# Edges in 128 partitions instead of 125, and a new order of gathers in a graph network kernel

## What was changed

The edges are laid out as 128 partitions of 784. Partition 0 holds only 432 of them; its other 352 places are empty, get chunk number 31, sort keys at the end, and rows behind the record table. Each load of keys or attributes is made of two: partitions 1 to 127, and partition 0. A scatter has 128 rows, and there are 784 of them. The one-hot degree count takes 14 columns a step, not 16. The store of the third sorted list is issued behind the loads of the first three blocks, and the key gathers follow the list gathers of blocks 0 to 2.

```diff
-EP = 125
-EC = E // EP
+EP = P
+EC = 784
+EF = E - (EP - 1) * EC
...
-KP = 16
+KP = 14
...
-        attr_v = t["edge_attr_64"].rearrange("(p j) d -> p j d", p=EP)
+        attr_0 = t["edge_attr_64"][0:EF, :].rearrange("(p j) d -> p j d", p=1)
+        attr_v = t["edge_attr_64"][EF:E, :].rearrange("(p j) d -> p j d", p=EP - 1)
...
-            sp.dma_start(key_i[0], t["dst"].rearrange("(p j) -> p j", p=EP)).then_inc(S["keys"], 16)
-            sp.dma_start(key_i[1], t["src"].rearrange("(p j) -> p j", p=EP)).then_inc(S["keys"], 16)
+            for l, name in enumerate(("dst", "src")):
+                sp.dma_start(key_i[l][1:EP, :], t[name][EF:E].rearrange("(p j) -> p j", p=EP - 1)).then_inc(S["keys"], 16)
+                sp.dma_start(key_i[l][0:1, 0:EF], t[name][0:EF].rearrange("(p j) -> p j", p=1)).then_inc(S["keys"], 16)
...
-            sp.wait_ge(S["sorted"], 3)
-            sp.dma_start(keyd.rearrange("(p x) -> p x", p=P), SBL[l_at]).then_inc(S["lnd"], 16)
...
-            for q in range(2):
-                sp.wait_ge(S[f"scat{q}"], SG * 16 * GT)
...
             for b in range(3):
                 load_block(heads0, Group(0, b), own0v)
+            sp.wait_ge(S["sorted"], 3)
+            sp.dma_start(keyd.rearrange("(p x) -> p x", p=P), SBL[l_at]).then_inc(S["lnd"], 16)
+            for q in range(2):
+                sp.wait_ge(S[f"scat{q}"], SG * 16 * GT)
...
-                hold(S[f"attr{q}"], (i + 1) * 16, i * 4 + 2 * q + 1)
+                hold(S[f"attr{q}"], (i + 1) * 32, i * 4 + 2 * q + 1)
...
-            gather(heads0, NB0, tab[0], lambda a: after(gp, S["av"], a.g - 3))
+
+            def taken0(a):
+
+                if isinstance(a.g, int) and a.g == 3:
+                    held[0] += 3
+                    gather_keys()
+                    held[0] -= 3
+                after(gp, S["av"], a.g - 3)
+            gather(heads0, NB0, tab[0], taken0)
...
-                nc.scalar.dma_start(recst[:, q, :, 0:D], attr_v[:, c, :]).then_inc(S[f"attr{q}"], 16)
+                nc.scalar.dma_start(recst[1:EP, q, :, 0:D], attr_v[:, c, :]).then_inc(S[f"attr{q}"], 16)
+                nc.scalar.dma_start(recst[0:1, q, :, 0:D], attr_0[:, bass.ds((j * 2 + q) * GT, GT), :]).then_inc(S[f"attr{q}"], 16)
```

More of the change, by code:

```diff
@@ L33 @@
 assert NG % 4 == 2 and NG <= P
+assert 0 < EF <= EC and EC % (2 * GT) == 0 and EF % (2 * GT) == 0 and EC % 28 == 0
 NG0 = 2 * NG
@@ L92, in sem @@
             return ctx.enter_context(nc.semaphore(name))
-        rec = nc.dram_tensor("rec_dram", (P * NT, REC), F).ap()
-        recv = rec.rearrange("(p t) f -> p t f", p=P)
+        rec = nc.dram_tensor("rec_dram", (P * NT + EC - EF, REC), F).ap()
+        recv = rec[0:P * NT, :].rearrange("(p t) f -> p t f", p=P)
         lin = nc.dram_tensor("lin_dram", (2, P * SWL), F).ap()
@@ L681, in _, with gather_keys @@
                 gp.indirect_dma_start(ps[:, l, :], None, tabl[:, :], row_of(nfi[:, l:l + 1])).then_inc(S["psg"], 16)
[L683 to L688, removed]
+            def gather_keys():
+                held_for(S["idx"], 1)
+                held_for(S["mtd"], 2 * 16)
+                held_for(S["lnd"], 3 * 16)
+                for k in range(NKB):
+                    n = P if k < NKB - 1 else LASTP
+                    gp.indirect_dma_start(TK[0:n, k * TE:(k + 1) * TE], None, windows, row_of(place[0:n, k:k + 1].bitcast(U))).then_inc(S["tkg"], 16)
             def gather(hd, n, table, taken):
@@ L767, in _, with stage @@
             act.wait_ge(S["rows"], 1)
-            def stage(i, q, first):
+            def stage(i, q, j):
                 c = bass.ds((i * 2 + q) * GT, GT)
-                if not first:
-                    act.wait_ge(S[f"scat{q}"], i * 16 * GT)
-                nc.scalar.dma_start(recst[:, q, :, 0:D], attr_v[:, c, :]).then_inc(S[f"attr{q}"], 16)
+                after(act, S[f"scat{q}"], i * 16 * GT)
+                nc.scalar.dma_start(recst[1:EP, q, :, 0:D], attr_v[:, c, :]).then_inc(S[f"attr{q}"], 16)
+                nc.scalar.dma_start(recst[0:1, q, :, 0:D], attr_0[:, bass.ds((j * 2 + q) * GT, GT), :]).then_inc(S[f"attr{q}"], 16)
                 nc.scalar.copy(recst[:, q, :, D:D + 1], lof[0][:, c].unsqueeze(2)).then_inc(S["recst"], 1)
                 nc.scalar.copy(rowst[:, q, :], rowidx[:, c]).then_inc(S["recst"], 1)
-            pairs(act, SG, stage)
+            full = EF // (2 * GT)
+            for q in range(2):
+                stage(0, q, 0)
+            with act.Fori(1, full) as i:
+                for q in range(2):
+                    stage(i, q, i)
+            with act.Fori(full, SG) as i:
+                for q in range(2):
+                    stage(i, q, i - full)
             for q in range(2):
@@ L894, in _ @@
             V.memset(vdum[:, 0:1], 0.0).then_inc(S["ev"], 1)
-            v.wait_ge(S["keys"], 32)
+            for l in range(2):
+                link(V.memset(cols(l)[0:1, EF:EC], 0.0))
+            v.wait_ge(S["keys"], 64)
             for l in range(2):
@@ L901, in _ @@
                 link(V.tensor_copy(bkf[l], key_i[l]))
+                link(V.memset(bkf[l][0:1, EF:EC], 31.0))
             link(V.memset(slot[0], 0.0))
@@ L937, in _ @@
                 link(V.scalar_tensor_tensor(slot[l], pos[0], float(NT), pos[1], ALU.mult, ALU.add))
-                V.tensor_copy(rowidx[:], slot[l]).then_inc(S["rows"], 1)
+                link(V.tensor_copy(rowidx[:], slot[l]))
+                v.wait_ge(S["pix"], 2)
+                V.tensor_scalar(rowidx[0:1, EF:EC], ramp_i[0:1, 0:EC - EF], float(P * NT), None, ALU.add).then_inc(S["rows"], 1)
             v.wait_ge(S["lin"], 1)
@@ L1138, in _ @@
                 link(V.scalar_tensor_tensor(SBL[0][0:EP, 0:EC], idf[l], 4096.0, idf[1 - l], ALU.mult, ALU.add))
+                link(V.memset(SBL[0][0:1, EF:EC], float(KEYEND)))
                 fill = SBL[0][:, EC:EC + NC * RK].rearrange("p (c m) -> p c m", m=RK)
@@ L1209, in _ @@
             link(V.scalar_tensor_tensor(keys, keys, 128.0, lof[0], ALU.mult, ALU.add))
-            V.scalar_tensor_tensor(keys, keys, 128.0, lof[1], ALU.mult, ALU.add).then_inc(S["cb"], 1)
+            link(V.scalar_tensor_tensor(keys, keys, 128.0, lof[1], ALU.mult, ALU.add))
+            V.memset(SBL[0][0:1, EF:EC], float(NC << 19)).then_inc(S["cb"], 1)
             v.wait_ge(S["cb"], 1)
```

## The program it belongs to

```python
edge_index = jnp.stack([src, dst]); edge_index_t = jnp.stack([src, dst], axis=1)
h = relu(layernorm(x)); x = x + L0(h, edge_index_t, ...)             # attention on edges taken both ways
h = relu(layernorm(x)); x = x + L1(h, edge_attr_64, ..., edge_index) # two layers of means, with the sum of h_r
h = relu(layernorm(x)); x = x + L2(h, src, dst, ...)                 # mean of messages
h = relu(layernorm(x)); x = x + L3(h, edge_index, ...)               # attention with 8 heads
# in L1: nbr_r = segment_sum(h_r, dst) * inv_deg   with h_r = edge_attr_64 (100000, 64)
# in L0: gl = ngl[src]; gr = ngr[dst]; score = (att * leaky_relu(gl + gr)).sum(-1); softmax over src; weighted sum of gr
```

## Baseline

| what | value |
|---|---|
| profiled execution: its own time, span | 6548.51 us, 6546.8 us |
| GpSimd (POOL) busy | 4069.3 us, 62% of the span |
| VectorE (DVE) busy | 4595.7 us, 70% |
| TensorE (PE), ScalarE (ACT) busy | 2701.1 us, 1291.2 us |
| record scatters, first and last start | 188.2 us, 1552.9 us |
| third sort done, first key gather, first list gather | 1604.3 us, 1627.2 us, 1638.5 us |
| VectorE waits for the key gathers | 35.3 us, once |
| VectorE waits for list gathers of the first attention | 188.9 us in 54 waits |

### Profiler output for the unedited kernel

The page is one execution under the profiler, slowest core; times in us unless marked ns, Lnnn a source line. Parts: engine busy times, 40 slices in busy tenths (PEclk is TensorE's granted clock), DMA queues, the critical chain, the costliest instruction groups (busy, mean ns, idle before and its releaser), DMA issues.

```text
span 6546.8 us, 58514 instructions
## 1 busy us (share of the span) xinstructions
PE 2701.1 (41%) x13440; PEld 1828.1 (28%) x13441; DVE 4595.7 (70%) x7056; ACT 1291.2 (20%) x4514; POOL 4069.3 (62%) x3976
## 2 busy tenths in 40 slices
PE   1667010100222222222222224367676377777755
PEld 0452000000222222222222223255454133333324
DVE  7885888886788888888888888232323367777655
ACT  0000000000111111111111110100000377777741
POOL 0777777777777777777777777300000777777740
PEclk6555555555555555555555555577875688888875
DMA  8112122211222222222222222053542123222220
GB/s 333 37 39 46 41 47 43 66 41 44 61 66 69 65 67 65 70 69 62 67 68 68 64 67 70 17 190 105 159 152 64 41 83 84 84 82 78 84 92 17
DMA packets 414116, 502.29 MB, mean 77 GB/s; under 512 B 230946, under 2 KB 266852, under 8 KB 406478
## 3 DMA queue, kind: packets, MB, share of 16 engines
q1 hardware_dynamic: 143018, 305.08, 13.8%
q0 software_dynamic: 131216, 133.88, 10.3%
q10 hardware_dynamic: 139668, 61.27, 3.4%
HBM read 295.34 MB, written 203.72 MB: 76 GB/s over the span
## 4 chain that ended last, share of the span: by engine, by line
POOL 58%; issue 21%; PE 9%; DVE 7%; DMA 5%; ACT 0%; POOLq 0%; DVEq 0%; SPq 0%; ACTq 0%
POOL arena L698 41%; POOL rec_dram L659 13%; PE acc L1826 3%; DMA oh<-mt_dram 2%; PE acc L1649 2%; POOL pdum L653 1%; DMA V<-in_edge_attr_dram 1%; PE acc L1651 1%; PE acc L1810 1%; POOL own_dram L677 1%; DVE arena L1448 1%; POOL arena L717 1%; DMA rec_dram<-V,rowst 1%; PE pt L1639 0%; PE acc L1777 0%
## 5 line engine op out<-in xcount | busy, mean ns | idle before, releaser
L698 POOL DMA_INDIRECT arena<-tab_dram,jst x2688 | 2787.2, 1037 | 806.7 <-issue 806.6
L659 POOL DMA_INDIRECT rec_dram<-V,rowst x800 | 1019.5, 1274 | 258.4 <-issue 254.9
L653 POOL TENSOR_TENSOR pdum<-pdum 128x1 f32<-128x1 f32 x302 | 92.7, 307 | 1202.8 <-DVE arena L1476 867.9
L1284 DVE TENSOR_TENSOR OHX<-iotab,OHX 128x1024 bf16<-128x1024 bf16 x544 | 665.8, 1224 | 74.2 <-DVE OHX L1284 33.8
L1769 PE MATMUL pw<-OHX 128*128 128x128 bf16 x1088 | 140.7, 311 | 843.5 <-DVE OHX L1284 843.5
L1769 PE MATMUL pt<-OHX 128*128 128x128 bf16 x1088 | 140.7, 311 | 832.6 <-DVE OHX L1284 832.6
L1777 PE MATMUL acc<-OHX,oh 128*128 128x64 f32 x1952 | 430.9, 422 | 21.9 <-DVE oh L1292 21.9
L839 ACT ACTIVATE arena<-arena,ew 128x64 f32<-128x64 f32 x1792 | 433.4, 333 | 32.9 <-PE acc L1850 32.9
L839 ACT ACTIVATE OHX<-arena,ew 128x64 f32<-128x64 f32 x1792 | 433.3, 333 | 2.9
L1777 PEld LDWEIGHTS acc<-OHX,oh 128*128 128x128 f32 x1952 | 420.7, 332 | 36.5 <-issue 36.5
L1722 PE MATMUL acc<-ident,oh 128*128 128x128 f32 x336 | 82.7, 428 | 819.5 <-DVE vdum L1102 819.5
(11 more groups left out here) (492 smaller groups left out, 6473.3 us busy)
## 6 DMA issues: line engine op xcount, KB each, us to landing
oh<-mt_dram SPq DMA_DIRECT2D x90, 512.0 KB, 3.6
arena<-tab_dram,jst POOLq DMA_INDIRECT x2688, 2.5
rec_dram<-V SPq DMA_DIRECT2D x2, 17568.0 KB, 68.6
OHX<-rec_dram SPq DMA_DIRECT2D x122, 288.0 KB, 3.6
mt_dram<-oh ACTq DMA_DIRECT2D x272, 128.0 KB, 1.7
oh<-mt_dram SPq DMA_DIRECT2D x75, 416.0 KB, 4.0
rows_dram<-V SPq DMA_DIRECT2D x28, 1056.0 KB, 3.9
rows_dram<-arena SPq DMA_DIRECT2D x28, 1056.0 KB, 4.3
```

Source lines behind the costliest of these rows:

```text
L653: nc.gpsimd.tensor_tensor(pdum[:, 1:2], pdum[:, 0:1], pdum[:, 0:1], ALU.add).then_inc(S["pd"], 1)
L659: gp.indirect_dma_start(rec[:, :], bass.IndirectOffsetOnAxis(ap=rowst[:, q, k:k + 1], axis=0), recst[:, q, k, :], None).then_inc(S[f"scat{ ...
L698: gp.indirect_dma_start(hd.G[:, a.r, j, :], None, table[:, :], row_of(jst[:, a.r, j:j + 1])).then_inc(S[f"{x}g{a.r}"], 16)
L1284: V.tensor_tensor(o[:, c.q], iotab[:].unsqueeze(1).to_broadcast([P, GT, P]), lo[:, bass.ds(c.u * GT, GT)].unsqueeze(2).to_broadcast([P, GT ...
```

## Forecast, written ahead of the run

The prediction took GpSimd to bound the stretch that the change touches. From 6548 us, +490 for the scatter stage, +25 for key loads and +20 for a buffer wait made +535 less a few: 7070 us, range 6840 to 7360.

## On the chip

The edit cost 5.6% of the run time.

The changed kernel takes 6914.27 us (median of 8 runs, 6908.61 to 6920.7) against 6549.48 us for the kernel before on the same chip: a ratio of 1.0557, 95% interval 1.0546 to 1.0569. The profiled execution has a span of 6911.6 us, 364.8 us more than before.

The account below looks back on a forecast made before the run.

Parts of the forecast that it names:

- The load of 127 partitions runs on one DMA engine: Attribute load: 127 is prime, so one engine carries it, 1016 x 17.9 = 18.2 us a load.
- The price of the scatter stage: Record scatters: 49 pairs of groups at 38 us, 1862 us against about 1370, so +490 us.
- Two loads beside each other on that engine: Attribute loads of both buffers on the same engine: two loads take 36.4 us per pair of groups.
- The later start: Key loads of 0.8 MB also go by one engine ahead of x: +25 us.
- The scatters' saving: Record scatters: 784 at 1.13 instead of 1.27 us save 110 us, sixteen fewer save 25.
- The new order: Gathers moved ahead, behind the scatters, leave block 4 waiting for a buffer: about 20 us back.
- The way to the other side: Attribute load spread as before, landing in about 5 us, so only savings count: 6433 us; chance of faster 0.13.

## Looking back

### Why the prediction was right, and where its sum was off

The forecast was 7070 us, within 6840 to 7360, from a sum of some +535 us. The kernel became 364.8 us slower, 6914.27 us, and the main cause is one load. After the change 127 partitions of edge attributes are loaded by one transfer, which by itself landed in 16.6 us, and in 17.1 with the small load of partition 0 behind it, against 5.2 us for 125 partitions before. Each group of eight scatters needs such a load, and takes only 12 to 14 us itself, so the load sets the pace: 98 groups of 16.8 us make 1647 us where 100 groups of 13.6 us made 1365. With that load divided into 112 and 15 partitions, and nothing else touched, the kernel took 6490 us instead of 6914. With the load of the kernel before divided into 113 and 12 partitions, nothing else touched, that kernel went from 6553 to 6816 us. Neither the layout, nor the order, nor the number of loads does it; 127 and 113, both prime, do.

Point by point:

- **The load of 127 partitions runs on one DMA engine.** Predicted, as 127 is prime, from the landing time of 125 partitions, which fitted five engines. Held by its times: from the issue of the large part to the landing of all parts it was 5.2 us with 125 partitions in one load, 17.1 with 127 and 1, 15.8 with 113 and 12, and 3.4 to 3.5 with 112, 15 and 1. The traces list no engine by number; that it is one is concluded from these times and the packets. The Trainium skill, "DMA: Bandwidth & Descriptors", section "Why a DMA increments its semaphore by 16 and not by 1", gives the rule (the largest divisor common to both sides' outer size, at most 16) and names 127 partitions as a case of one engine; the order of these four landing times agrees with it.
- **The price of the scatter stage**, put at +490 us, was +282. This is the term that was mis-sized. It was counted as 38 us a pair of groups, two loads of 18.2 us with scatter packets beside them, and 1862 us in all; the pair took 33.6 us and the stage 1647. A load of 1016 packets landed in 16.6 us with its fixed part, 16.3 ns a packet, so the figure of 17.9 ns, a packet's time in its queue, overstated what a load needs for one, and next to nothing came on top for the scatters: two loads of 16.6 us are 33.2 of the 33.6.
- **Two loads beside each other on that engine.** The sum took them as work in a row of an engine that is never idle, 36.4 us a pair, and said nothing of what releases a load. In a row they ran, by another way: each was issued only as the other buffer's landed, so they never lay beside each other. With the small load left out and ScalarE's queue free, the distance stayed 16.5 to 16.7 us, and the landing of the last scatter, stretched from 3.0 to 5.6 us, was what the refill waited for. That the scatters' share on the loaded engine is what lands late fits these times, but was not shown by itself.
- **The later start**, put at +25 us, was +44. VectorE began on the nodes' features, x, 24.9 us later, the size put down, for which no working was given. Dividing the loads of the edges' keys ahead of it brought the row numbers from 211.6 back to 183.0 us and the first scatter from 217.3 to 188.1, 29 us; the other 15 us are the first attribute load, which the sum had left out.
- **The scatters' saving.** Predicted from the 128-row scatter of the nodes' own rows, 1.06 us in the mean: 1.13 instead of 1.27. Measured 1.091, and 954 ns at the least, where the 125-row scatter never went under 1182. It came, and lay off the path: GpSimd spent it waiting for loads.
- **The new order**, put at +20 us, for the buffer that the fifth block of neighbours' rows (block 4) would wait for. From the last own scatter to the last list gather the changed kernel took 45.9 us longer, and no wait for a buffer is in it: GpSimd waited 26.1 us for the lists of block 3, which SyncE loads only after VectorE has worked up the keys, and 5.5 us for the first lists, and the list gathers themselves were busy 9.6 us longer. What the order alone costs beside slow loads was not run. With all loads divided the same order saved 69.7 us, as it lets GpSimd gather through the 124.0 us in which it otherwise waits for the sort.
- **The way to the other side** was the load spread as before, 6433 us: 135 us saved by the scatters, 20 lost to the order. It did not happen. With the attribute and key loads divided, the same layout and order took 6468.66 us, 1.3% under the kernel before and 36 above that price. Its terms were each too small: the scatter stage was 154 us shorter, and the stage of the list gathers, with the key gathers in it, 66 us longer.

The total missed by 156 us where the price of the scatter stage was 208 too high: the start and the order were put 45 us too low, and that these offset part of it is luck.

### What to carry to other kernels

Before changing how many partitions a plain load covers, look at the divisors of that number: 112 and 15 partitions in two loads, with 1 in a third, landed in 3.4 us, 125 in one took 5.2, and 127 in one took 16.6. In a stage with two buffers, add up a buffer's round (the refill's landing, its group of work, the landing of what the work sends off) and compare it with two groups of work. Before it was 5.2, some 12 and 3.0 us against 26.4, so GpSimd set the pace; with the load of 127 partitions it was 17.1, 11.4 and 5.4 us, which make the 34 us that a pair of groups took there, and GpSimd waited. And where a change has two halves, one that frees an engine and one that gives it something to do, time them together: the faster scatters alone, with divided loads and the old order, made the kernel 0.2% faster, and with the new order 1.3%.

### What the runs showed of the hardware

- An indirect scatter of 125 rows took 1182 ns at the least and 1274 in the mean over 800 of them; one of 128 rows took 954 at the least and 1091 in the mean over 784, and 1107 with all loads divided. More rows were cheaper, by 0.17 to 0.23 us an instruction. Why was not looked into.
- With all loads divided, the own scatters ran while VectorE sorted between SBUF tiles and took 1.14 us as a rule; in the changed kernel they ran with VectorE idle and took 0.958.
- A 2 KB load issued right behind the load of 127 partitions stood in ScalarE's queue for 14.3 us. Behind loads of 112 and 15 partitions the issue of the same load took 0.6 to 0.7 us.
- While a load of 127 partitions was under way, the last scatter of a group landed in 5.4 to 5.6 us, where it took 3.0 in the kernel before and, around 1000 us with all loads divided, 2.3 to 2.4; the mean share of all 16 DMA engines in that stage was 13%. That it waits for the one engine of the load was not shown.
